# Graph network, pairwise layer: units of the hidden tensor dealt anew over four groups, eight slots, reciprocal and weights moved

## The diff under test

HID has eight group slots instead of four. Of every four groups ACT now forms unit 0 in the first three and none in the fourth; DVE forms unit 1 of the second and unit 0 of the fourth; POOL forms the others. POOL and ACT go by pairs: POOL waits once per pair, ACT forms its units after all squares of the pair, with the square root between the two. DVE takes the reciprocal after two of the last four sums of the preceding pair and the weights after the third; the fold, its own unit and the keeping of UP come later in the pair. JUNK moves out of the shared ARENA and to half the size, UP moves onto the bytes of APART, and so DVE waits for the stores of those ahead of its first pair; slots 4 to 7 are filled only once APART is written.

```diff
--- before.py
+++ after.py
@@ -40,7 +40,7 @@
 GW = UG * P
 GROUPS = GRAPHS * P // UG
 GPG = P // UG
-RING = 4
+RING = 8
 BANKS = 8
 GRING = 3
 BODY = GRING * GPG
@@ -51,8 +51,10 @@
 QUAD = 4
 QUADS = P // QUAD
 PARTS = 3
-ACT_UNIT = 0
-DVE_UNIT = 1
+CYCLE = 4
+ON_ACT = ((0,), (0,), (0,), ())
+ON_DVE = ((), (1,), (), (0,))
+assert BODY % CYCLE == 0 and HEAD % CYCLE == 0
 PAIRS = GROUPS // 2
 BIG = 3.0e38
 
@@ -91,7 +93,7 @@
         MEANS = sb("MEANS", [P, 4])
         IDENT = sb("IDENT", [P, P])
         GAMR = sb("GAMR", [P, P])
-        RAMP = sb("RAMP", [P, GPG]); SENT = sb("SENT", [P, 1])
+        RAMP = sb("RAMP", [P, P // (CYCLE * UG), 3]); SENT = sb("SENT", [P, 1])
         DIAGE = sb("DIAGE", [P, P])
         MRAW = sb("MRAW", [GRAPHS, P], U8); MROW = sb("MROW", [GRAPHS, P])
         SEL = sb("SEL", [P, QUADS], BF16)
@@ -120,8 +122,8 @@
 
 
         HID = share(0, RING * GW).rearrange("p (r u j) -> p r u j", r=RING, u=UG)
-        JUNK = share(RING * GW, BANKS * QUAD * P // 2, BF16).rearrange("p (r u l) -> p r u l", r=BANKS, u=QUAD)
-        UP = share(3 * SLOTS * CW, GRING * QUAD * P).rearrange("p (h u l) -> p h u l", h=GRING, u=QUAD)
+        JUNK = sb("JUNK", [P, BANKS // 2, QUAD, P], BF16)
+        UP = share(RINGS + SLOTS * CW, GRING * QUAD * P).rearrange("p (h u l) -> p h u l", h=GRING, u=QUAD)
         AROWS = sb("AROWS", [P, GRING, QUAD * P], BF16)
         PBS = sb("PBS", [P, GRING, P]); NAS = sb("NAS", [P, GRING, P]); ADJS = sb("ADJS", [P, GRING, P])
         VAR = sb("VAR", [P, RING, UG]); STD = sb("STD", [P, 2, 2 * UG])
@@ -167,8 +169,16 @@
         def pslot(k):
             return (HEAD + k) // 2 % 2
 
+        def on_act(k):
+            return ON_ACT[(HEAD + k) % CYCLE]
+
         def on_dve(k):
-            return (HEAD + k) % 2 == 1
+            return ON_DVE[(HEAD + k) % CYCLE]
+
+        def formed(table, it, k):
+            per = [len(u) for u in table]
+            done, r = divmod(HEAD + k + 1, CYCLE)
+            return it * (BODY // CYCLE * sum(per)) + (done * sum(per) + sum(per[:r]))
 
         def gslot(k):
             return (HEAD + k) // GPG % GRING
@@ -336,8 +346,9 @@
             nc.gpsimd.memset(EPSC[:], EPS).then_inc(pool_const, 1)
             nc.gpsimd.memset(RAMP[:], 1.0).then_inc(const_step, 1)
             pool.wait_ge(const_step, 3)
-            nc.gpsimd.affine_select(out=RAMP[:], in_=RAMP[:], compare_op=ALU.not_equal, fill=0.0, base=-ACT_UNIT,
-                                    pattern=[[-UG, GPG]], channel_multiplier=1).then_inc(pool_const, 1)
+            nc.gpsimd.affine_select(out=RAMP[:], in_=RAMP[:], compare_op=ALU.not_equal, fill=0.0, base=0,
+                                    pattern=[[-CYCLE * UG, P // (CYCLE * UG)], [-UG, 3]],
+                                    channel_multiplier=1).then_inc(pool_const, 1)
             nc.gpsimd.affine_select(out=IDENT[:], in_=IDENT[:], compare_op=ALU.not_equal, fill=1.0, base=0,
                                     pattern=[[-1, P]], channel_multiplier=1).then_inc(ident_ready, 1)
             for t in range(PARTS):
@@ -381,25 +392,29 @@
             def pool_hidden(g, k):
                 if first_unit(k) == 0:
                     wait_apart(pool, staged[gslot(k)], turn(g, k) * 48 + 48)
-                for u in range(DVE_UNIT + on_dve(k), UG):
+                for u in range(len(on_act(k)) + len(on_dve(k)), UG):
                     j = first_unit(k) + u
                     ins = nc.gpsimd.tensor_scalar(HID[:, slot(k), u, :], NAS[:, gslot(k), :],
                                                   PBS[:, gslot(k), j:j + 1], -BIG, ALU.min, ALU.max)
                 ins.then_inc(pool_hid, 1)
 
-            def pool_group(it, k):
-                wait_apart(pool, z_ready, 2 * group_at(it, k) + 2)
+            def pool_pair(it, k):
+                wait_apart(pool, z_ready, 2 * group_at(it, k) + 4)
                 pool_hidden(group_at(it, k + RING), k + RING)
-
-            for g in range(RING):
+                pool_hidden(group_at(it, k + RING + 1), k + RING + 1)
+
+            for g in range(SLOTS):
                 pool_hidden(g, g - HEAD)
-            for k in range(-HEAD, 0):
-                pool_group(0, k)
+            pool.wait_ge(a_part2, CHUNKS)
+            for g in range(SLOTS, RING):
+                pool_hidden(g, g - HEAD)
+            for k in range(-HEAD, 0, 2):
+                pool_pair(0, k)
             with pool.Fori(0, ITERS - 1) as it:
-                for k in range(BODY):
-                    pool_group(it, k)
-            for k in range(BODY - RING):
-                pool_group(ITERS - 1, k)
+                for k in range(0, BODY, 2):
+                    pool_pair(it, k)
+            for k in range(0, BODY - RING, 2):
+                pool_pair(ITERS - 1, k)
 
 
             def scale_u(n, c, k):
@@ -489,9 +504,10 @@
             def act_hidden(g, k):
                 if first_unit(k) == 0:
                     act.wait_ge(staged[gslot(k)], turn(g, k) * 48 + 48)
-                j = first_unit(k) + ACT_UNIT
-                nc.scalar.activation(HID[:, slot(k), ACT_UNIT, :], NAS[:, gslot(k), :], ACT.Relu,
-                                     bias=PBS[:, gslot(k), j:j + 1], scale=-1.0).then_inc(act_hid, 1)
+                for u in on_act(k):
+                    j = first_unit(k) + u
+                    nc.scalar.activation(HID[:, slot(k), u, :], NAS[:, gslot(k), :], ACT.Relu,
+                                         bias=PBS[:, gslot(k), j:j + 1], scale=-1.0).then_inc(act_hid, 1)
 
             def deviation(m, k):
                 s = slot(k)
@@ -504,28 +520,33 @@
                 b = bank_at(k, q)
                 for u in range(QUAD):
                     i = q * QUAD + u
-                    ins = nc.scalar.activation(JUNK[:, b, u, :], PS[:, b, u * P:u * P + P],
+                    ins = nc.scalar.activation(JUNK[:, b % (BANKS // 2), u, :], PS[:, b, u * P:u * P + P],
                                                ACT.Square, accum_out=VAR[:, slot(k), i:i + 1])
                 ins.then_inc(squared, 1)
 
-            def act_group(it, k):
-                g = group_at(it, k)
-                squares(g, k, 0)
-                squares(g, k, 1)
-                if k + RING < BODY or not isinstance(it, int) or it < ITERS - 1:
+            def act_pair(it, k):
+                more = k + RING < BODY or not isinstance(it, int) or it < ITERS - 1
+                for e in range(2):
+                    for q in range(2):
+                        squares(group_at(it, k + e), k + e, q)
+                if more:
                     act_hidden(group_at(it, k + RING), k + RING)
-                if k % 2 == 1:
-                    deviation(it * (BODY // 2) + (HEAD + k) // 2, k - 1)
-
-            for g in range(RING):
+                deviation(it * (BODY // 2) + (HEAD + k) // 2, k)
+                if more:
+                    act_hidden(group_at(it, k + RING + 1), k + RING + 1)
+
+            for g in range(SLOTS):
                 act_hidden(g, g - HEAD)
-            for k in range(-HEAD, 0):
-                act_group(0, k)
+            act.wait_ge(a_part2, CHUNKS)
+            for g in range(SLOTS, RING):
+                act_hidden(g, g - HEAD)
+            for k in range(-HEAD, 0, 2):
+                act_pair(0, k)
             with act.Fori(0, ITERS - 1) as it:
-                for k in range(BODY):
-                    act_group(it, k)
-            for k in range(BODY):
-                act_group(ITERS - 1, k)
+                for k in range(0, BODY, 2):
+                    act_pair(it, k)
+            for k in range(0, BODY, 2):
+                act_pair(ITERS - 1, k)
 
 
             act.wait_ge(deg_ready, 1)
@@ -624,7 +645,7 @@
                 nc.vector.tensor_reduce(MEANS[:, 0:1], W2[:], AX.X, ALU.add)
                 nc.vector.tensor_reduce(MEANS[:, 1:2], B2R[:], AX.X, ALU.add)
                 dve.wait_ge(pool_const, 3)
-                nc.vector.tensor_reduce(SENT[:], RAMP[:], AX.X, ALU.min)
+                nc.vector.tensor_reduce(SENT[:], RAMP[:].rearrange("p a b -> p (a b)"), AX.X, ALU.min)
                 nc.vector.tensor_copy(MROW[:], MRAW[:])
                 nc.vector.tensor_scalar(E3P1[:], E3[:], 1.0, None, ALU.add).then_inc(setup_step, 1)
                 dve.wait_ge(setup_step, 1)
@@ -654,9 +675,10 @@
 
             def hidden(g, k):
                 wait_apart(dve, staged[gslot(k)], turn(g, k) * 48 + 48)
-                j = first_unit(k) + DVE_UNIT
-                nc.vector.tensor_tensor(HID[:, slot(k), DVE_UNIT, :], PBS[:, gslot(k), j:j + 1].broadcast_to([P, P]),
-                                        NAS[:, gslot(k), :], ALU.min).then_inc(hid_ready, 1)
+                for u in on_dve(k):
+                    j = first_unit(k) + u
+                    nc.vector.tensor_tensor(HID[:, slot(k), u, :], PBS[:, gslot(k), j:j + 1].broadcast_to([P, P]),
+                                            NAS[:, gslot(k), :], ALU.min).then_inc(hid_ready, 1)
 
```

(33 more changed lines are left out.)

## What the kernel has to compute

```python
h = jnp.maximum(_layernorm(x, axis=-1), 0.0)
hi = jnp.einsum('bsh,hk->bsk', h, W1[:H])
hj = jnp.einsum('bsh,hk->bsk', h, W1[H:])
h2 = jax.nn.relu(hi[:, :, None, :] + hj[:, None, :, :] + b1)   # 64 x 128 x 128 x 128
y = jnp.einsum('bijk,kl->bijl', h2, W2) + b2
y = _layernorm(y, gamma, beta)
x = x + jnp.einsum('bij,bijh->bih', adj, y)
```

## Where the time went without the edit

| | us |
|---|---|
| median of 3 runs | 2982.53 (2972.13 to 2986.31) |
| the profiled execution | 2970.05, span 2968.3 |
| PE busy | 2692.5 (91%) |
| DVE busy | 2667.7 (90%) |
| ACT busy | 2725.1 (92%) |
| POOL busy | 2478.6 (84%) |
| ACT squares L507, each with its read of the sum, x8192 | 2272.0 |
| POOL units L386, x6656 | 2361.8 |
| DVE sums L682, x7936 | 2109.0 |
| ACT units L493, x1024 | 609.3 |
| DVE units L658, x512 | 159.9 |

### Profiler output for the unedited kernel

The page is one execution under the profiler, slowest core; times in us unless marked ns, Lnnn a source line. Parts: engine busy times, 40 slices in busy tenths (PEclk is TensorE's granted clock), DMA queues, the critical chain, the costliest instruction groups (busy, mean ns, idle before and its releaser), DMA issues.

```text
span 2968.3 us, 91670 instructions
## 1 busy us (share of the span) xinstructions
PE 2692.5 (91%) x19809; PEld 2389.2 (80%) x19809; DVE 2667.7 (90%) x10717; ACT 2725.1 (92%) x18403; POOL 2478.6 (84%) x6766
## 2 busy tenths in 40 slices
PE   5789998999999989899998999989999999999978
PEld 4568888888888888888888888888888888888867
DVE  6869898898988989899898998989889898898988
ACT  6889999999999999999999999999999999999956
POOL 3599898898988989889898898989889898898832
PEclk9999999999999999999999999999999999999979
DMA  3310000000000000000000000000000000000012
GB/s 97 103 27 7 11 10 11 7 10 11 10 11 7 10 11 10 11 7 10 11 10 11 7 10 11 10 8 10 10 11 10 7 10 11 11 10 21 2 33 67
DMA packets 96483, 49.98 MB, mean 17 GB/s; under 512 B 30673, under 2 KB 95825, under 8 KB 95825
## 3 DMA queue, kind: packets, MB, share of 16 engines
q1 hardware_dynamic: 95824, 42.83, 5.2%
HBM read 23.93 MB, written 10.49 MB: 12 GB/s over the span
## 4 chain that ended last, share of the span: by engine, by line
ACT 73%; issue 9%; PE 9%; DVE 6%; DMA 1%; POOL 1%; SPq 0%; DVEq 0%; ACTq 0%; POOLq 0%
ACT ARENA L507 62%; ACT ARENA L493 8%; PE PS L883 4%; DVE ARENA L682 4%; PE PS L809 3%; PE PS L875 1%; ACT ARENA L435 1%; ACT STD L499 1%; DMA ARENA<-in_adj 1%; DVE ARENA L678 0%; PE PS L919 0%; DVE FOLD L689 0%; PE PS L844 0%; POOL ARENA L353 0%; SPq L264 0%
## 5 line engine op out<-in xcount | busy, mean ns | idle before, releaser
L386 POOL TENSOR_SCALAR ARENA<-NAS,PBS 128x128 f32<-128x128 f32 x6656 | 2361.8, 375 | 282.7 <-PE PS L883 261.1
L507 ACT ACTIVATE ARENA<-PS 128x128 bf16<-128x128 f32 x8192 | 2272.0, 439 | 137.4 <-PE PS L883 136.5
L507 ACT ACTIVATION_READ_ACCUMULATOR ARENA<-PS 128x1 f32 x8192 | 2182.5, 373 | 0.0
L682 DVE SCALAR_TENSOR_TENSOR ARENA<-PS,W,ARENA 128x128 f32<-128x128 f32 x7936 | 2109.0, 337 | 6.0 <-issue 5.9
L883 PE MATMUL PS<-NW2C,ARENA 128*128 128x128 f32 x14336 | 1965.8, 278 | 0.0
L883 PEld LDWEIGHTS PS<-NW2C,ARENA 128*128 128x128 f32 x14336 | 1883.9, 195 | 35.8
L875 PE MATMUL PS<-AROWS,SEL 128*128 128x512 bf16 x2048 | 795.6, 388 | 131.1 <-DVE ARENA L682 83.5
L493 ACT ACTIVATE ARENA<-NAS,PBS 128x128 f32<-128x128 f32 x1024 | 609.3, 595 | 0.0
L883 PE MATMUL PS<-W2C,ARENA 128*128 128x128 f32 x2048 | 426.7, 291 | 54.0 <-issue 48.6
L883 PEld LDWEIGHTS PS<-W2C,ARENA 128*128 128x128 f32 x2048 | 339.2, 191 | 135.5 <-issue 68.4
L875 PEld LDWEIGHTS PS<-AROWS,SEL 128*128 128x128 bf16 x2048 | 202.6, 99 | 271.9 <-DVE ARENA L682 198.4
(11 more groups left out here) (86 smaller groups left out, 865.6 us busy)
## 6 DMA issues: line engine op xcount, KB each, us to landing
ARENA<-in_adj SPq DMA_DIRECT2D x32, 256.0 KB, 3.6
a_scratch<-ARENA SPq DMA_DIRECT2D x16, 384.0 KB, 3.6
AROWS<-a_scratch SPq DMA_DIRECT2D x64, 96.0 KB, 2.0
X<-in_x SPq DMA_DIRECT2D x16, 256.0 KB, 3.7
PBS<-PB SPq DMA_DIRECT2D x64, 64.0 KB, 1.8
NAS<-NA SPq DMA_DIRECT2D x64, 64.0 KB, 2.0
ADJS<-in_adj SPq DMA_DIRECT2D x64, 64.0 KB, 1.9
out_x<-X SPq DMA_DIRECT2D x16, 256.0 KB, 2.4
```

The source lines that it names most:

```text
L386: ins = nc.gpsimd.tensor_scalar(HID[:, slot(k), u, :], NAS[:, gslot(k), :], PBS[:, gslot(k), j:j + 1], -BIG, ALU.min, ALU.max)
L507: ins = nc.scalar.activation(JUNK[:, b, u, :], PS[:, b, u * P:u * P + P], ACT.Square, accum_out=VAR[:, slot(k), i:i + 1])
L682: ins = nc.vector.scalar_tensor_tensor(out=UP[:, h, u, :], in0=z, scalar=W[:, pslot(k), w:w + 1], in1=UP[:, h, u, :], op0=ALU.mult, op1=AL ...
```

## A guess before measuring

ACT was taken to bound each pair at 4.90 us. Removing units gives 74 us, less some 15 for small waits and 3 for the start: about 57 us gained, 2925 us predicted, range 2898 to 2962.

## On the chip

New time over old: 0.9715, so faster.

The changed kernel takes 2896.03 us (median of 4 executions, 2891.51 to 2897.65); the kernel before takes 2981.11 us beside it (4 executions, 2972.13 to 2986.31). The ratio is 0.9715 (95% interval 0.9689 to 0.9742): 85 us faster. The forecast was 2925 us with 2898 to 2962 as its range, so the direction was right and the time lies 2 us under the range. The profiled execution took 2897.08 us.

The account below looks back on a forecast made before the run.

Parts of the forecast that it names:

- 0.145 us per pair, 74 us in all: ACT's pace in the pair loop: every second pair loses a 0.29 us unit, 4.90 to 4.755 us per pair, 512 pairs.
- the 15 us held back by small waits: Pair loop: ACT, POOL and DVE within 2% of each other, so small waits keep some 15 of the 74 us.
- 3 us for a later start: Start of the pairs: DVE's first pair now waits for stores, costing some 3 us more.
- the moved reciprocal and weights fill an idle of DVE that was not what bound the pair: DVE's order within a pair: moving these two operations fills idle time off the path; no gain was counted for it.
- The prediction's own sum for DVE, 4.68 us: DVE per pair: 4.58 us without a fold, 5.38 with one, averaging 4.68 over eight, just under ACT's new 4.755.
- the worst case named: DVE becomes the bound: stalls around reciprocal and weights add 0.3 us, 4.98 per pair, about 3024 us; slower 0.05.
- POOL, at 4.85 us a pair slower than ACT, needs eight slots to work through the stall of the turn: POOL per loop turn: 116.4 us against ACT's 119.6 with its stall; eight slots let it keep up, four did not.

## Afterwards

### Why the prediction had the direction and missed the size

**The main cause.** ACT set the pace at 4.90 us per pair. One of its four units per four groups was taken away, 0.29 us from its start to the next square, and pairs now take 4.62 and 4.91 us in turn. The 85 us are in the main this. With everything of the change but that removal the kernel took 2957.3 us, and with it 2894.0 us on the same chip (there with four slots, which made no difference). The prediction had this step right: 0.145 us per pair, 74 us in all; the two profiles differ by 73 us. With nothing but the new deal of units on the kernel before, the gain was 41 us: there the missing unit stood ahead of the square root.

**What failed first: the 15 us held back by small waits.** The prediction kept 15 of the 74 us for waits among three engines within 2% of each other, and 3 us for a later start, which leaves 56 (it wrote about 57). The waits did not come: 24 pairs with their stall went from 124.55 to 121.21 us, 3.35 of the 3.48 us (24 x 0.145) that the removed unit gives, and all pairs together gained 72 us, so 2 us were kept and not 15. The 3 us for a later start did not come either: the first square root starts at 177.5 us, before at 178.4. These two terms are most of the distance between the forecast of 2925 us and the measured 2896, but not all: with both at nothing the prediction's sum gives 2908 us (2982.5 less 74), still inside its range. The other 12 us or so, which took the time 2 us under the range, are the part of the gain that no profile shows (the last paragraph of this section), and in that part the miss stays open.

**What failed second: "the moved reciprocal and weights fill an idle of DVE that was not what bound the pair".** True of the kernel before, false of the new pace. With ACT at 4.765 us DVE must stay under that, and in the changed kernel only its new order does. The table has mean distances from one start to the next on DVE, from the traces between 250 and 2700 us; its sums are 0.254 to 0.256 us apart when nothing holds them, and DVE's need per pair is 16 x 0.255 plus the three operations plus an eighth of fold and keeping. The last column but one has the share of pairs in which the reciprocal had to wait for its square root (it starts over 0.27 us after the sum ahead of it; turns of the loop left out). All other numbers are us.

| kernel | reciprocal | weights | unit | fold + keeping | DVE's need | pair measured | DVE waits for the root | time |
|---|---|---|---|---|---|---|---|---|
| before | 0.168 | 0.120 | 0.259 | 0.63 | 4.71 | 4.898 | 78% | 2975 |
| changed | 0.175 | 0.134 | 0.212 | 0.59 | 4.67 | 4.763 | 46% | 2896 |
| before, only units dealt anew (DVE's old order) | 0.167 | 0.120 | 0.279 | 0.61 | 4.72 | 4.841 | 66% | 2935 |
| changed, DVE's old order | 0.174 | 0.168 | 0.354 | 0.78 | 4.87 | 4.868 | 13% | 2958 |
| changed, reciprocal and weights back | 0.164 | 0.425 | 0.207 | 0.67 | 4.96 | 4.928 | 0% | 2992 |
| changed, unit behind the weights | 0.169 | 0.150 | 0.319 | 0.58 | 4.79 | 4.797 | 14% | 2924 |

In the first three rows the pair is longer than DVE's need, DVE often waits for ACT, and ACT sets the pair; in the last three the pair is DVE's need, within 0.03 us, and DVE seldom waits. With the old order put back into the changed kernel it took 2957.7 us, 64 us more: nearly all that the removed unit had given. So the reordering of DVE is worth little while ACT needs 4.90 us and is the condition for the gain in the changed kernel. The prediction's own sum for DVE, 4.68 us, could not show this, nor does the 4.71 of the kernel before: both lie under 4.765. The same order needs 4.71 us in the kernel before, 4.72 with only the units dealt anew and 4.87 in the changed kernel.

**What did not come: the worst case named.** The prediction feared that weights one sum behind the reciprocal, and sums one sum behind the weights, would stall and make the kernel slower. One sum between is nearly enough (0.134 us on average from the weights to the next start); it is none between that stalls (0.425 us), while a unit right behind the weights that does not read them starts 0.12 to 0.17 us after them. On VectorE the Trainium skill, page "VectorE: DVE Perf Modes", section "The DRAIN you can't avoid", says of a chain of tensor copies, each of which waits for the pipe to empty, that "the semaphore costs nothing extra here", and that an operation that is not held starts earlier. These traces agree with the second (sums that take 0.33 us start 0.258 us apart) and not with the first: the sum that waits for the result of the operation just ahead starts 0.29 us later than with a sum between.

**What failed third: POOL, at 4.85 us a pair slower than ACT, needs eight slots to work through the stall of the turn.** POOL's 13.5 units cost 4.79 us a pair, not 4.85, as they start 0.355 us apart and not 0.359; over ACT's pace that is 0.6 us per turn of the loop, not 2.3, against 6 us that POOL waits in each turn. With four slots, which the prediction said were too few for it, the kernel took 2894.0 us.

**What stays open.** The measured gain is 85 us in the first comparison and the profiled one 73. The kernel before took 2981 us there and 2975, 2975 and 2969 us in the later comparisons, on three chips. Its two profiles, of 2970.05 and 2968.8 us, agree from the first square root to the last (2641.9 and 2640.6 us), and differ by 4 us each in what lies ahead and behind, in opposite directions. The 12 us are therefore not located; the kernel with everything but the removed unit, 18 us faster than before at the same length of pair, points the same way without showing where. Also open is why DVE's unit behind the weights costs 0.354 us in the changed kernel with DVE's old order and 0.259 in the kernel before. That POOL is at work beside it does not by itself explain it: POOL was in 453 of 473 cases in the kernel before (0.260 us; 0.226 in the other 20), and in all 486 of the changed kernel, where the unit stands among the sums and costs 0.212. The Trainium skill, page "GPSIMD Engine Reference", section "1. Specifications", says that GpSimd shares its SBUF interfaces with VectorE and that instructions with two SBUF inputs contend, as this unit has. The trace of the changed kernel agrees for POOL: its units start 0.42 us apart where a unit of DVE runs beside them and 0.355 us apart on average. How much of the cost on DVE is this contention is not shown, as no run took POOL's work away.

### What to carry to other kernels

When work is taken from the engine that sets the pace, add up every other engine's need, from starts to next starts, and do not trust a margin of one or two per cent: DVE's old order needed 4.71 us before, under the new pace of 4.765, but 4.87 in the changed kernel, and would have eaten most of the gain. Add it up again in the changed kernel. Keep one independent instruction between a small result and its first reader on the same engine, and take out a unit that does not fill such a gap: the same unit was worth 0.29 us behind the square root and 0.15 us ahead of it, of which only 0.04 at its own place. A long share of the chain of work (POOL, 62%) on an engine that is merely always busy says little; the alternating length of the pairs names the engine that sets the pace.

### What the runs showed of the hardware

- VectorE: a 128x16 product read by the very next instruction (with a semaphore between) holds that instruction back to 0.425 us from start to start; with one 128x128 sum between, 0.134 us; an instruction right behind it that does not read it starts 0.12 to 0.17 us after it.
- ScalarE: a square root that needs the accumulated sum of the last square starts 0.03 us (median) after the reading of that sum ends, in the changed kernel with a 128x128 unit between and in the kernel with only the new deal with none. That is 0.64 us and 0.60 us from the square's start, so the unit costs 0.04 us there. Where the reading is short (0.31 us instead of 0.46), the root follows its unit by 0.29 us instead of 0.40.
- VectorE: one 128x128 tensor_tensor of two SBUF inputs takes 0.20 to 0.44 us to the next start. Moving it alone from among the sums to right behind the weights took it from 0.212 to 0.319 us on average; behind the weights it took 0.259 us in the kernel before and 0.354 us in the changed kernel with DVE's old order.
